# A graph-attention layer and an edge layer on one core: where VectorE and TensorE load the tile numbers of a batch into registers

## The edit

The loads of the 26 tile numbers are moved within each batch. On VectorE they stood ahead of the batch's first compare and now stand behind the second one, ahead of the first use of a number (L1058). On TensorE they stood ahead of the batch's first matmul and now stand behind the sum of the second tile, ahead of the first `expand` of the batch. Number, size and source of the loads are as before, and so is every other instruction and its order.

```diff
             def batch(i, q, ahead3=True, ahead2=True, ahead1=True, table=""):
                 b, n = 2 * i + q, 2 * i + q + 1
-                regs = bins(ENG.DVE, b, BT)
                 for t in range(BT):
                     if ahead2:
                         hot(b + 2, q, t)
@@ -1052,6 +1051,7 @@
                         dve.wait_ge(sem("fac_ps"), n)
                         V.tensor_scalar(fac, fac_ps, 1.0, None, ALU.add).then_inc(sem("r_step"), 1)
                     if t == 1:
+                        regs = bins(ENG.DVE, b, BT)
                         dve.wait_ge(sem("r_step"), 4 * b + 4)
                         dve.wait_ge(sem("acc_done"), b * (BT + 1) + 1)
                         a = acc[:, bass.ds(regs[0], 1), :].rearrange("p a (h m) -> p (a h) m", h=H)
@@ -1510,8 +1510,6 @@
             def batch(b, q, ahead2=True, ahead1=True, first=False, table=""):
-                if ahead2:
-                    regs = bins(ENG.PE, b + 2, BT)
                 pe.wait_ge(sem("g_ready"), b + 1)
                 pe.wait_ge(sem("wide_ready"), b * BT + 1)
                 pe.matmul(fac_ps, OH[0:1, 2 * q, 0:P], ru[:, 2, :], start=True, stop=True).then_inc(sem("fac_ps"), 1)
@@ -1530,6 +1528,8 @@
                         last = pe.matmul(PSB[3 + t % 2][:, k * H * MW:(k + 1) * H * MW], OH[:, (t + 2 * q) % 4, k * P:(k + 1) * P],
                                          flat(msg[:, t, :, :]), start=True, stop=True)
                     last.then_inc(sem("agg_ready"), 1)
+                    if ahead2 and t == 1:
+                        regs = bins(ENG.PE, b + 2, BT)
                     if t == 22:
                         count(b, q)
                         if table == "runs":
```

## The computation

```python
h = jnp.maximum(_layernorm(x, axis=-1), 0.0)
# _L0_gnn_ref(h, ...):
h = (x @ W.T).reshape(N, H, OUT)
a_src = (h * att_src).sum(-1)
a_dst = (h * att_dst).sum(-1)
alpha = jax.nn.leaky_relu(a_src[src] + a_dst[dst], NEG_SLOPE)
amax = jax.ops.segment_max(alpha, dst, num_segments=N)
ex = jnp.exp(alpha - amax[dst])
denom = jax.ops.segment_sum(ex, dst, num_segments=N)
w = ex / denom[dst]
msg = h[src] * w[:, :, None]
out = jax.ops.segment_sum(msg, dst, num_segments=N)
```

## The kernel as it stood

| | |
|---|---|
| time, median of 3 runs | 5826.57 us (5826.37 to 5827.34) |
| profiled execution, its own time | 5834.07 us |
| its span | 5832.1 us |
| PE busy in the span | 5119.7 us (88%) |
| DVE busy | 3992.3 us (68%) |
| GpSimd (POOL) busy | 3961.1 us (68%) |
| ScalarE (ACT) busy | 2883.3 us (49%) |

### Its profile

One profiled execution on the slowest core, in us unless ns is written; L12 is line 12 of the kernel. 1 busy time (PEld: TensorE's weight loads), 2 busy tenths in 40 slices (PEclk: granted clock), 3 DMA queues, 4 the chain that ended last, 5 costly groups with the idle time before them and its releaser, 6 DMA issues.

```text
span 5832.1 us, 160478 instructions
## 1 busy us (share of the span) xinstructions
PE 5119.7 (88%) x34498; PEld 4037.2 (69%) x34499; DVE 3992.3 (68%) x14406; ACT 2883.3 (49%) x8241; POOL 3961.1 (68%) x3713
## 2 busy tenths in 40 slices
PE   4788888878888886999999999998997999999999
PEld 3666767667776764676666666666665777777777
DVE  6778878878877877555445555544445888888887
ACT  3555555555555553333333333332223777777776
POOL 4777777777777774777777777777776555555543
PEclk6889888988988987999999999999998999999999
DMA  4422222222222244999988999888886998899897
GB/s 108 160 53 53 53 52 53 53 53 53 53 53 53 53 108 129 276 266 255 252 252 253 260 259 251 251 257 252 249 255 182 213 215 213 212 215 216 212 212 189
DMA packets 860123, 991.94 MB, mean 170 GB/s; under 512 B 307992, under 2 KB 663224, under 8 KB 859774
## 3 DMA queue, kind: packets, MB, share of 16 engines
q1 hardware_dynamic: 662494, 608.23, 40.3%
q0 software_dynamic: 190592, 378.22, 24.5%
q10 hardware_dynamic: 6816, 3.38, 0.2%
HBM read 726.65 MB, written 262.76 MB: 170 GB/s over the span
## 4 chain that ended last, share of the span: by engine, by line
PE 58%; issue 11%; DMA 10%; POOL 9%; DVE 8%; DVEq 3%; ACT 2%; POOLq 0%; ACTq 0%; SPq 0%
PE bank L1698 12%; PE bank L1530 11%; PE bank L1621 8%; PE bank L1623 7%; PE bank L1688 7%; DMA xr<-arena 7%; POOL xr L542 5%; POOL arena L494 4%; PE bank L1456 2%; DVE arena L1042 2%; DVE arena L935 2%; PE bank L1611 1%; DMA arena<-h_tab,arena 1%; PE bank L1679 1%; DMA arena<-p_tab,arena 1%
## 5 line engine op out<-in xcount | busy, mean ns | idle before, releaser
L494 POOL DMA_INDIRECT arena<-h_tab,arena x1612 | 1594.6, 989 | 562.4 <-issue 407.4
L542 POOL DMA_INDIRECT xr<-arena x1612 | 1623.4, 1007 | 511.6 <-issue 383.9
L1530 PE MATMUL bank<-arena 128*128 128x136 f32 x6448 | 1295.8, 329 | 78.2 <-DVE arena L1042 7.7
L703 ACT ACTIVATE arena<-bank 128x256 f32<-128x256 f32 x1612 | 593.5, 385 | 1444.1 <-PE bank L1623 943.7
L1621 PE MATMUL bank<-arena 128*128 128x256 f32 x3224 | 1037.4, 404 | 114.3 <-DVE arena L1236 68.9
L556 POOL DMA_INDIRECT arena<-p_tab,arena x428 | 668.0, 1561 | 660.4 <-DMA arena<-p_tab,arena 440.5
L1530 PEld LDWEIGHTS bank<-arena 128*128 128x128 f32 x6448 | 969.7, 212 | 163.9 <-issue 66.4
L621 ACT ACTIVATE arena<-bank 128x256 bf16<-128x256 bf16 x1612 | 616.6, 383 | 937.0 <-PE bank L1456 847.2
L1623 PE MATMUL bank<-arena 128*128 128x256 f32 x3224 | 983.7, 387 | 0.0
L1698 PE MATMUL bank<-arena 128*128 128x257 f32 x3424 | 899.9, 385 | 4.5 <-ACT arena L780 2.8
L1042 DVE TENSOR_TENSOR arena<-arena,bank 128x272 f32 x1612 | 692.7, 430 | 158.5 <-PE bank L1530 131.8
(11 more groups left out here) (253 smaller groups left out, 6519.3 us busy)
## 6 DMA issues: line engine op xcount, KB each, us to landing
arena<-xr SPq DMA_DIRECT2D x428, 516.0 KB, 4.0
arena<-q_tab SPq DMA_DIRECT2D x1612, 128.0 KB
arena<-in_edge_attr SPq DMA_DIRECT2D x61, 832.0 KB, 9.3
arena<-rel_tab SPq DMA_DIRECT2D x124, 224.0 KB
arena<-h_tab,arena POOLq DMA_INDIRECT x1612
xr<-arena POOLq DMA_INDIRECT x1612
arena<-rel_tab SPq DMA_DIRECT2D x124, 192.0 KB
xr<-arena SPq DMA_DIRECT2D x26, 516.0 KB
```

The source lines that it names most:

```text
L494: pool.indirect_dma_start(G[:, q, t, :], None, h_tab, bass.IndirectOffsetOnAxis(ap=idx[:, q, t:t + 1], axis=0)).then_inc(sem(f"gath{q}"), 16)
L542: pool.indirect_dma_start(xr, bass.IndirectOffsetOnAxis(ap=pos[:, q, t:t + 1], axis=0), Rb[:, t, :], None).then_inc(sem(f"scat{m}"), 16)
L1530: last = pe.matmul(PSB[3 + t % 2][:, k * H * MW:(k + 1) * H * MW], OH[:, (t + 2 * q) % 4, k * P:(k + 1) * P], flat(msg[:, t, :, :]), start ...
```

## Timing with the edit

About level: a run takes 0.12% more time than it did.

| | before | after |
|---|---|---|
| median of 32 runs | 5828.62 us (5814.90 to 5837.25) | 5835.29 us (5820.78 to 5844.23) |
| ratio, 95% interval | | 1.0012 (1.0006 to 1.0017) |
| span of the profiled execution | 5832.1 us | 5837.3 us |
| TensorE's busy time | 5119.7 us | 5166.1 us |

The kernel became slower by about 7 us. That is a small step, but its interval does not touch 1. One execution of a kernel further down (the kernel before with added matmuls: 8349.56 us at a granted clock of 0.764) fell in the chip's slow state and is left out of its figures; every other run counts.

A forecast was written before the change was run, and what follows sets the result against it. GpSimd was taken to set the pace, with about 67 of 67.6 us a pair its own. Of at most 15 us to be won over 31 pairs, 3 us was taken, giving 5824 us, range 5802 to 5840.

The forecast's parts named there:

- GpSimd sets the pace: In the batch loop, GpSimd's 52 gathers take 67.6 us a pair of batches, about 67 us of it its own.
- little of a shorter head reaches the end: At batch heads, TensorE wins 0 to 1.5 us a batch, but only about 3 us of the total is taken as gain.
- a shorter head only lengthens the wait: At L954 in every second batch, VectorE's wait for gathers, 1.5 us each time, grows when the head shortens.
- at most 0.5 us a pair could be won: In GpSimd's gathers, at most some 0.5 us a pair, 15 us over 31 pairs; 3 us was taken.
- VectorE's loads run beside two sums and TensorE's own come back exposed: At the batch head, about 2 us of TensorE's 4.3 us idle goes, about 2 us returns behind the second sum.
- 4.3 us a batch of idle time: TensorE's idle time per batch before the change, of which about 2 us would go and about 2 us come back.
- the row of 95.4 us: TensorE's waiting for VectorE's first compare at batch heads, 95.4 us in 51 batches between 400 and 2150 us.
- The rival that was named: Near TensorE's heads, the slow clock lasts longer, costing 0.7 us beyond slack in 31 pairs: 5848 us; slower by over 0.2%, chance 0.12.
- 1.6 us of slack: Slack in each pair of batches, which the rival has the slow clock exceed by 0.7 us.

## Review

### Why the prediction was wrong

The forecast was 5824 us, within 0.2% of before as the likeliest case, and a small gain of about 3 us. The measured step was a small loss: ratio 1.0012 (1.0006 to 1.0017), about 7 us. The time lay in the range and the step was small, as said, but it went the other way. That it stayed small is in part luck: a gain and a loss that the forecast did not have, 1.0 and 1.5 us in each pair of batches, nearly cancelled.

In what follows a batch is even or odd by its number; an odd one is the second of a loop turn. The wait for the gathers is the one at step 4 of a batch on VectorE (L954), and a slow sum is one of TensorE's at the low clock, 1.25 us instead of 0.73.

**The main cause.** The change put more of TensorE's low clock on the way that GpSimd waits for, and there it costs more than the shorter heads give. GpSimd's second to tenth gather for an even batch wait for TensorE's first ten sums of the even batch two ahead, and its gaps all lie there. The way to these sums starts at the end of the wait for the gathers in the odd batch ahead. In that odd batch TensorE's first two sums now run fast, it then pauses for 1.7 us behind the second, until VectorE, which has its loads there, has made its third compare, and it reaches the wait with the clock low. Behind the wait come 3.0 slow sums instead of 1.3, and from L954 to the tenth addition it is 9.0 us instead of 8.1. In the even batch 1.1 slow sums stand where there was none, 0.6 us, and the head is 0.96 us shorter. The whole way to the even batch's tenth addition went from 42.3 to 42.8 us, GpSimd's gaps from 0.65 to 1.08 us a pair, and a pair of batches from 67.56 to 67.98 us. The test: matmuls were added that compute nothing (36 in an even and 44 in an odd batch, 34 of them ahead of the wait for the gathers), so that TensorE was idle for only 0.3 us at that wait. The changed kernel then had no slow sum behind it, gaps of 0.05 us and a pair in 66.62 us, and was faster than the kernel before by 0.52% (ratio 0.9948, 0.9934 to 0.9962), although it waited longer for gathers than any other kernel.

**That GpSimd sets the pace: right.** In the kernels before and after and in the one with 34 added matmuls, its gathers back to back (0.95 + 0.305 us, 52 times) and the time by which some are longer make up 67.0, 66.9 and 66.6 us of a pair of 67.6, 68.0 and 66.6 us.

**That little of a shorter head reaches the end: right in the loop.** With VectorE's loads moved alone a pair took 67.57 us against 67.56 before. The gain of that kernel, ratio 0.9990 (0.9982 to 0.9999), lies by its trace mostly in the last batches, from 197.2 to 190.1 us, where gathers run out. The prediction did not look at these.

**That a shorter head only lengthens the wait: the step that failed.** The prediction said that a shorter head lengthens the wait at L954, and then counted only what could be won, 3 us. It put at nothing what the change does to the clock behind that wait. The wait did grow, from 1.4 to 2.6 us in odd batches, but the sums behind it took 0.95 us longer. That idle time at the wait has a part in this is shown by two kernels that differ in nothing else: with 14 added matmuls ahead of it 2.1 slow sums stood behind it, with 34 there was none. The Trainium skill, in "TensorE: Matmul & The Clock Gate", section "HAM oscillation — how this bites in real kernels", describes a kernel in which each wait for a transfer lets the engine fall to its low clock and the next group of matmuls starts slow. This trace agrees in part: the sums behind the wait are slow, granted clock 0.50 from 1146 to 1152 us. But in that batch the clock had fallen ahead of the wait, at 1142.33 us, 1.5 us behind the end of the pause of 1.70 us behind the second sum.

**That at most 0.5 us a pair could be won: mis-sized.** The gap of 0.65 us that GpSimd showed over its usual 0.30, at the tenth gather of a batch, was counted as GpSimd's own, once a loop turn. It came in every second loop turn (11 of 24), and it is not GpSimd's alone: each time the gather started 3.29 us behind the end of TensorE's tenth sum, and with TensorE kept busy the gap disappeared. The pair went down by 0.94 us (67.56 to 66.62), 29 us over 31 pairs: 0.6 us of it are GpSimd's gaps (0.65 to 0.05) and 0.3 us gathers that took longer than 0.95 us (1.66 to 1.33).

**That VectorE's loads run beside two sums and TensorE's own come back exposed: about the right size, from the wrong cause.** The prediction had about 2 us of TensorE's idle time go and about 2 us come back, with 0 to 1.5 us a batch left as gain. In even and odd batches 2.2 and 1.9 us went from the heads, 0.7 and 1.7 us came back behind the second sum, and 0.7 us a batch was left. (The 4.3 us a batch of idle time that it started from are 4.1: the row of 95.4 us holds waits behind L954 too.) But what came back is not TensorE's loads. VectorE's loads last longer than the two sums, its third compare came 3.0 to 3.2 us behind the second, and TensorE's next transpose started 0.06 to 0.11 us behind that compare: its own loads were hidden beside VectorE's once more. With TensorE's loads moved alone the pause was 0.6 us.

**The two halves.** VectorE's move alone gives a ratio of 0.9990, TensorE's alone 1.0082, both 1.0012. With VectorE's alone TensorE keeps 2.2 us of idle time for its loads at the head of an odd batch, and its slow sums lie there; with both moved the head is 0.6 us, the first two sums are fast, and more sums at the low clock come behind the wait.

**The rival that was named: the right cause by another path.** It said that the slow clock would last longer and a pair cost more than its 1.6 us of slack, 0.7 us in each of 31 pairs. The low clock did last longer, 507 us instead of 396 between 400 and 2150 us, and the loss was 0.42 us a pair in the loop. But the slack was not used up, it grew. And the amount of low clock is not all: with VectorE's loads moved alone it was 498 us, without the loss. In odd batches 4.0 slow sums lay ahead of the wait there and 1.3 behind it, 1.9 and 3.0 after the whole change.

**What stays open.** With VectorE's loads moved in all batches and TensorE's in the odd ones only, the trace showed the rhythm of the whole change (67.98 us a pair), but the 11 runs gave a ratio of 1.0001 (0.9992 to 1.0010). So the times do not settle that odd batches alone carry the loss. And with fewer added matmuls (14 instead of 34 ahead of the wait for the gathers) the changed and the unchanged kernel had ratios of 0.9969 and 0.9958, whose intervals overlap: the difference is as large as that of the change. The changed one still had 2.1 slow sums behind the wait and the unchanged one 0.5, which fits the clock, but the unchanged one was not run with 34, so that the whole loss is the clock's is argued from the sum of the parts and not shown by a pair of runs. Why the tenth gather of every second loop turn starts 3.29 us behind its sum, where others start 0.76 us behind theirs, and why some gathers take longer than 0.95 us, no run shows. All figures by batch come from one profiled execution of each kernel.

### What to carry to other kernels

Before idle time is shortened or moved on an engine that waits for another one later, ask what its clock will be when that wait ends: a longer wait is only free if the work behind it runs as fast as before. When another engine's gap is read, find out which of this engine's results it waits for, and follow the way back from there. Loads that already run beside another engine's are hidden; move the ones that others wait for (here VectorE's, which held up the first compare) and leave the rest. Look at what stands behind the loads in their new place as well: here it was the third compare, and TensorE waited for it. Where TensorE waits in every turn and a slower engine's work hangs on what follows, matmuls that compute nothing can pay: here 36 added to an even batch and 44 to an odd one took about 0.5% off the time.

### What was not expected of the hardware

- Matmuls whose result nobody reads, 36 in an even batch and 44 in an odd one, made the kernel faster by 0.5%: the granted clock of the stretch went from 0.86 to 1.00.
- The clock can stay low while the engine works: in the odd batch shown of the kernel after, TensorE was busy for 3.00 of 3 us at a granted clock of 0.50 (1149 to 1152 us).
- A gap on GpSimd that the profile puts down to "issue", 0.95 us before and 1.78 us after, hung on TensorE: the gather behind it started 3.29 us behind the end of TensorE's tenth sum in both, and the gap was gone in the kernel with 34 added matmuls ahead of the wait.
- The same kernel differs by up to 15 us to each side of its median from run to run (5820.78 to 5844.23 us in 32 runs of the kernel after).
